# Four re-written step orders in a one-core S4-attention and feed-forward kernel: the same steps, another sequence on TensorE, DVE, GpSimd and ScalarE, other PSUM banks

## The chip, the cores and the metric

One core of one Trainium2 chip. The metric is device time of one execution in microseconds (us); a kernel is run several times and the median is taken.

## The reference, cut to what matters

Input x is 8 sequences of 256 tokens with 128 features (fp32). Attention is two causal convolutions along the 256 tokens, and a product over 8x8 head pairs:

```python
q, k, v = (jnp.einsum('bld,ed->bel', u, W) + b[None, :, None] for W, b in ...)
k = causal_conv(k, ssm_k_kernel) + ssm_k_D[:, None] * k       # by FFT of length 512
kv = k_heads[:, None] * v_heads[None, :]                      # per head: 8 x 8 products
y = causal_conv(kv, ssm_kernel) + kv * D
y = (q_heads * y).sum(axis=1)
x = layernorm(x + y @ Wo.T + bo)
h = silu(x @ w1.T * s1) * (x @ w2.T * s2)                     # 128 -> 512
h = gelu(h @ h1.T * s);  h = gelu(h @ h2.T * s)               # 512 -> 512, twice
x = layernorm(x + h @ w3.T * s3)                              # 512 -> 128
```

## The kernel before, in words

**Tiles.** The 16 tiles of 128 tokens form 4 chunks c of 4 tiles (512 columns). Chunks 0 and 1 hold the first 128 tokens of the sequences, 2 and 3 the second, so chunks 2 and 3 also need the products of 0 and 1.

**Steps.** The whole kernel is a list of small steps for each of four engines, written out in four strings (PE_ORDER line 53, DVE_ORDER 72, ACT_ORDER 86, POOL_ORDER 98) and parsed by steps_of (line 106). `a 0 1-3` means the steps a 0 1, a 0 2 and a 0 3. On TensorE `@5` gives the PSUM bank (2 KB a partition, 8 of them) that a step writes, `@57` the two banks of an up step. Each engine walks its list strictly in order; before each step it waits for semaphores that count the steps of a kind that are done. build turns "step X is the n-th of its kind" into the count to wait for (nth, line 123 on), so a changed order changes all counts by itself. Before it writes a bank, TensorE waits for the step that reads the bank's previous content (into, line 711). A step that stands behind a waiting one waits as well.

The steps, with the engine, the lines and what they wait for:

- TensorE: qkv t (tile t's k, v, q; lines 775, 777), spec, fwd c part and inv c r (the Fourier transform of k and its inverse; 784, 797; inv waits for GpSimd's add or addx), head c p (the convolution of two heads, waits for kv c p; one pair of fp32 matmuls for c below 2, line 812, two for c 2 and 3, lines 811 and 812), ytr, wo (828), x1tr, up c ob (w1 and w2 for 128 of the 512 hidden features; waits for x1l c), hid layer c ob (one 512x512 layer, 8 matmuls over hi and lo parts of the input, needs all four lo or lop of the layer before, one for each pair of matmuls), down, ztr; for the last chunk hidh half ob and downt half k, in halves. All of up, hid, down and hidh go through line 852.
- DVE: qkve t (adds the bias to tile t; 591), mul and mulx c i (spectrum times coefficients, near and far; 606), qy c p (product with q; 616), ys c p (sum over heads; 625), xbo c (x + bo, both in SBUF; 633), res, bn (644 on), x1l, gate (659), lo (rounding rest of a hidden block; 665), w3s, zres, zbn, nrm1 (second normalisation; each is followed by a store of its unit on the SP queue, 370).
- ScalarE: xrev, spe, k2 c (copies inv's result out of its bank; 482), wsum, wround and wflag (weights rounded to fp32r, and a test whether the rounding lost anything), yT, nrm, x1h, act (Silu for layer 0, Gelu for 1 and 2; 532), hi (552), z, acth.
- GpSimd: add and addx c r term (401, 414), kv c p (products of k and v; 426), lop (as lo, on GpSimd, for two of four blocks of layer 0; 432), rs and zrs (inverse roots; 392, 394).

**What orders the work.** fwd c needs the four qkve of its chunk. mul and mulx free fwd's bank. add or addx need them, inv needs add or addx, k2 needs inv, kv needs k2, head needs kv. act uses a ring of 4 buffers that its lo or lop must have left 4 activations before. up 0 0 is the first step behind the branch on the weights' test. A store waits for its nrm1 and SP handles the stores in the order of the nrm1 in DVE_ORDER.

```python
                    elif old[0] == "fwd":
                        c, part = i
                        terms = (1, 2) if part else (0, 3)
                        pe.wait_ge(mul_ready, max(nth["mul", c, j] for j in terms))
                        if c < HALF:
                            pe.wait_ge(mulx_ready, max(nth["mulx", c, j] for j in terms))
```

Of the kernel before, what the change touches and what calls it, by code (L numbers as in the profile page):

```python
# [989 lines left out]
```

## Time and profile before

| | |
|---|---|
| median of 3 runs | 174.63 us (174.58 to 175.46) |
| span of the profiled execution, first to last instruction (the profile shows no other time of it) | 173.0 us |
| busy: TensorE matmul, DVE, ScalarE, GpSimd | 164.4, 125.0, 99.4, 79.8 us |
| granted TensorE clock, mean | 0.995 |
| DMA | 9.51 MB, nearly all in the first 30 us |

Times in the rows count from the start of the span. Matmuls overlap each other, so the distance from one start to the next is what a matmul costs, and a shown duration has a tail of some 0.16 us more. The profile names lines, not steps; the n-th instruction of a line on an engine is the n-th step of its kind in that engine's list, so every start can be given its step.

### The profile page before, as it was taken

Reading aid. Unit: us, or ns where it says so; the run is one execution under the profiler, and the core shown is the slowest. Engines: PE = TensorE matmul, PEld = TensorE weight load, DVE = VectorE, ACT = ScalarE, POOL = GpSimd, SP = SyncE. Lnnn points to the kernel's source line nnn. Section 1 sums busy time; section 2 is a strip of 40 time slices with the busy share of each in tenths; the row PEclk is TensorE's granted clock in tenths of the full one; section 3 lists DMA queues with packets and bytes.
Section 4 is the critical chain, followed back from the end, with each engine's and each line's share of the span. In section 5 each row is a group of like instructions: output and inputs, shape, how many; then the busy total and the mean of one; then the engine's idle time right before and its main releaser. Section 6 shows DMA issues by size and latency. Waiting matters only on the chain.

```text
span 173.0 us, 2538 instructions
## 1 busy us (share of the span) xinstructions
PE 164.4 (95%) x790; PEld 132.8 (77%) x790; DVE 125.0 (72%) x258; ACT 99.4 (57%) x163; POOL 79.8 (46%) x88
## 2 busy tenths in 40 slices
...
DMA packets 8271, 9.51 MB, mean 55 GB/s; under 512 B 896, under 2 KB 6336, under 8 KB 8256
## 3 DMA queue, kind: packets, MB, share of 16 engines
...
q10 hardware_dynamic: 432, 0.45, 0.8%
q8 instruction: 9, 0.15, 0.4%
...
## 4 chain that ended last, share of the span: by engine, by line
PE 72%; POOL 13%; DVE 5%; issue 5%; ACT 2%; POOLq 1%; DVEq 0%; ACTq 0%
PE psum L852 44%; PE psum L812 9%; PE psum L811 6%; POOL kv0a L426 5%; POOL xs_b L414 4%; POOL xs_a L414 3%; PE psum L888 2%; PE psum L903 2%; PE psum L828 2%; PE psum L777 1%; DVE prod_a L606 1%; DVE xs_a L606 1%; DVE tok L591 1%; PE psum L797 1%; PE psum L775 1%
## 5 line engine op out<-in xcount | busy, mean ns | idle before, releaser
L852 PE MATMUL psum<-hidden,wr 128*128 128x512 f32 (+1 forms) x312 | 67.6, 372 | 0.0
L852 PEld LDWEIGHTS psum<-hidden,wr 128*128 128x128 f32 x312 | 54.2, 189 | 9.7
L665 DVE TENSOR_TENSOR hidden<-ring,hidden 128x512 fp32r<-128x512 f32 x36 | 27.0, 764 | 23.3 <-ACT hidden L552 23.3
L532 ACT ACTIVATE ring<-psum,scales 128x512 f32<-128x512 f32 x44 | 29.8, 688 | 18.7 <-PE psum L852 18.3
L552 ACT ACTIVATE hidden<-ring 128x512 fp32r<-128x512 f32 x44 | 26.7, 630 | 2.7 <-DVE ring L659 2.2
L426 POOL TENSOR_TENSOR kv<-tok,k 128x512 f32<-128x512 f32 x16 | 16.7, 1070 | 19.1 <-PE psum L812 16.8
L625 DVE TENSOR_REDUCE y<-qy 128x64 f32<-128x512 f32 x32 | 20.7, 672 | 0.1
L616 DVE TENSOR_TENSOR qy<-psum,tok 128x512 f32<-128x512 f32 x32 | 20.8, 676 | 0.0
L432 POOL TENSOR_TENSOR hidden<-ring,hidden 128x512 fp32r<-128x512 f32 x8 | 11.9, 1487 | 18.7 <-ACT hidden L552 18.7
L392 POOL TENSOR_SCALAR rstd<-mv 128x4 f32<-128x4 f32 (+1 forms) x9 | 2.5, 276 | 36.3 <-DVE mv L698 29.9
L812 PE MATMUL psum<-kv,toep 128*128 128x256 f32 x64 | 19.0, 379 | 0.0
L852 PE MATMUL psum<-x1T,wr 128*128 128x512 f32 x64 | 17.1, 407 | 0.2 <-ACT k L482 0.2
L852 PEld LDWEIGHTS psum<-x1T,wr 128*128 128x128 f32 x64 | 11.7, 188 | 2.9 <-ACT k L482 0.7
L812 PEld LDWEIGHTS psum<-kv,toep 128*128 128x128 f32 x64 | 12.2, 190 | 1.7
L659 DVE SCALAR_TENSOR_TENSOR ring<-psum,scales,ring 128x512 f32<-128x512 f32 x16 | 11.7, 744 | 2.1 <-ACT ring L532 2.1
L591 DVE TENSOR_TENSOR tok<-psum,bqkv 128x384 f32<-128x384 f32 x16 | 8.0, 550 | 5.6 <-PE psum L777 5.6
L482 ACT ACTIVATE k<-psum 128x512 f32<-128x512 f32 x4 | 2.4, 592 | 15.9 <-PE psum L797 15.9
L777 PE MATMUL psum<-wqkv,xTb 128*128 128x256 f32 x32 | 10.5, 412 | 0.0
L532 ACT ACT_TABLE_LOAD x8 | 10.3, 1283 | 0.1
L811 PE MATMUL psum<-kv0a,toep 128*128 128x256 f32 x32 | 9.5, 379 | 0.0
L811 PE MATMUL psum<-kv0b,toep 128*128 128x256 f32 x32 | 9.5, 379 | 0.0
L426 POOL TENSOR_TENSOR kv0a<-tok,k 128x512 f32<-128x512 f32 x8 | 9.3, 1188 | 0.0
...
## 6 DMA issues: line engine op xcount, KB each, us to landing
...
```

Source lines behind the costliest of these rows:

```text
L414: g.tensor_tensor(t, t, other, ALU.add if r or term == 1 else ALU.subtract)\
L426: g.tensor_tensor(kv_of(c, p).rearrange("p (n j i) -> p n j i", j=NH, i=NH), vs, ks, ALU.mult)\
L432: g.tensor_tensor(t[:, 1, b[2], :], ring_of(b), t[:, 0, b[2], :].bitcast(F32), ALU.subtract)\
L532: nc.scalar.activation(ring_of(b), src, func, scale=scale).then_inc(act_ready, 1)
L552: nc.scalar.activation(hidden[slot][:, 0, ob, :], ring_of(b), ACT.Copy).then_inc(hi_ready, 1)
L616: v.tensor_tensor(qy[:, n % 2].rearrange("p (n j i) -> p n j i", j=NH, i=NH), src.rearrange("p (n j i) -> p n j i", j=NH, i=NH), qs, ALU.m ...
L625: v.tensor_reduce(y[:, c % 2, :, p * PW:(p + 1) * PW], qy[:, n % 2].rearrange("p (b m n) -> p b m n", b=CT, m=PW), AX.X, ALU.add)\
L665: v.tensor_tensor(t[:, 1, b[2], :], ring_of(b), t[:, 0, b[2], :].bitcast(F32), ALU.subtract)\
L777: nc.tensor.matmul(out[:, 0:2 * P], xTb[:, t, :], wqkv[:, 0:2 * P], start=True, stop=True)\
L811: nc.tensor.matmul(head(out), t[:, P:], head(kv_of(c - HALF, p)), start=True, stop=False)
L812: ins = nc.tensor.matmul(head(out), t[:, 0:P], head(kv_of(c, p)), start=(c < HALF), stop=True)
L852: ins = nc.tensor.matmul(out, wt, xt, start=(i == 0), stop=(i == len(todo) - 1))
```

## The change

All four strings are replaced, and nothing else. The steps are the same ones, 144 on TensorE, 189 on DVE, 133 on ScalarE and 65 on GpSimd, each with the same instructions; only their sequence and TensorE's banks differ. The DMAs of the SP queue stay in their order. The diff, cut to the lines that the text below speaks of:

```diff
--- before.py
+++ after.py
 PE_ORDER = """
-    qkv 0 @0; qkv 1 @1; qkv 2 @2; qkv 3 @3; spec @4; fwd 0 0 @5; fwd 0 1 @6; qkv 4 @7; qkv 5 @0; qkv 6 @1; qkv 7
-    @2; qkv 8 @3; qkv 9 @4; qkv 10 @6; inv 0 0 @7; inv 0 1; fwd 1 1 @0; fwd 1 0 @1; qkv 11 @2; qkv 12 @3; qkv 13
-    @5; qkv 14 @7; head 0 0 @4; head 0 1 @6; fwd 2 0 @2; fwd 2 1 @3; wtest @5; head 0 2 @7; head 0 3 @4; head 0
-    4 @2; head 0 5 @5; head 0 6 @3; qkv 15 @6; inv 1 0 @7; inv 1 1; head 0 7 @4; fwd 3 0 @6; fwd 3 1 @7; head 1
-    0 @2; inv 2 0 @5; inv 2 1; head 1 1 @6; head 1 2 @7; head 1 3 @5; head 1 4 @3; ytr 0 @4; head 1 5 @2; head 1
...
-    4 @5; wo 1 @4; head 2 5 @6; up 0 0 @13; inv 3 0 @7; head 2 6 @0; head 2 7 @4; up 0 1 @13; inv 3 1; x1tr 1
-    @2; up 0 2 @57; up 0 3 @13; head 3 0 @6; head 3 1 @0; hid 1 0 0 @5; up 1 0 @74; up 1 1 @13; hid 1 0 1 @2;
...
-    @0; hid 2 1 1 @6; hid 2 1 2 @7; hid 2 1 3 @5; x1tr 3 @2; up 2 0 @41; up 2 1 @03; down 1 @6; up 2 2 @75; up 2
-    3 @14; ztr 1 @0; up 3 0 @36; up 3 1 @25; up 3 2 @71; up 3 3 @40; hid 1 2 0 @3; hid 1 2 1 @6; hid 1 2 2 @2;
-    hid 1 2 3 @5; hid 1 3 0 @1; hid 1 3 1 @7; hid 1 3 2 @3; hid 1 3 3 @0; hid 2 2 0 @4; hid 2 2 1 @6; hid 2 2 2
-    @2; hid 2 2 3 @5; hidh 0 0 @1; hidh 1 0 @7; down 2 @3; downt 1 0 @04; hidh 1 1 @6; ztr 2 @2; hidh 1 2 @5;
-    downt 1 1; hidh 1 3 @1; downt 1 2; hidh 0 1 @7; downt 1 3; hidh 0 2 @3; hidh 0 3 @6; downt 0 0 @25; downt 0
...
+    qkv 0 @6; qkv 3 @1; qkv 1 @5; qkv 2 @2; spec @0; fwd 0 0 @3; fwd 0 1 @5; qkv 8 @7; qkv 4 @2; qkv 9 @6; qkv 6 @0; qkv
+    10 @2; qkv 5 @1; qkv 7 @4; inv 0 0 @5; inv 0 1; fwd 1 1 @1; fwd 1 0 @0; qkv 11 @4; qkv 12 @6; qkv 14 @2; qkv 13 @5;
+    head 0 0 @3; fwd 2 0 @6; fwd 2 1 @3; head 0 3 @2; head 0 1 @4; head 0 5 @3; wtest @7; inv 1 0 @5; head 0 2 @7; qkv
+    15 @6; inv 1 1; head 0 6 @4; fwd 3 1 @7; head 0 4 @6; fwd 3 0 @5; head 1 0 @2; inv 2 0 @7; head 0 7 @3; inv 2 1;
...
+    3 @7; head 1 7 @3; head 2 1 @5; head 2 2 @4; x1tr 0 @3; ytr 1 @2; head 2 4 @6; wo 1 @2; head 2 6 @1; head 2 7 @0; up
+    0 0 @43; head 2 5 @2; up 0 1 @56; inv 3 0 @4; inv 3 1; up 0 3 @32; x1tr 1 @7; up 0 2 @56; head 3 0 @2; head 3 1 @4;
+    hid 1 0 1 @6; hid 1 0 0 @0; hid 1 0 2 @3; hid 1 0 3 @1; head 3 2 @3; ytr 2 @1; hid 2 0 0 @4; hid 2 0 1 @6; hid 2 0 2
...
+    1 @3; up 2 3 @46; up 2 2 @37; ztr 1 @1; up 3 0 @20; up 3 2 @45; up 3 1 @67; up 3 3 @10; hid 1 2 2 @2; hid 1 2 0 @5;
+    hid 1 2 1 @4; hid 1 2 3 @1; hid 1 3 3 @6; hid 1 3 0 @2; hid 1 3 2 @5; hid 1 3 1 @2; hid 2 2 0 @1; hid 2 2 3 @6; hid
+    2 2 2 @3; hid 2 2 1 @2; hidh 1 0 @5; hidh 1 1 @4; hidh 0 0 @7; hidh 1 2 @3; downt 1 0 @51; down 2 @6; hidh 1 3 @2;
+    downt 1 1-2; ztr 2 @0; hidh 0 3 @6; downt 1 3; hidh 0 1 @4; hidh 0 2 @0; downt 0 0 @25; downt 0 1-3
 DVE_ORDER = """
-    qkve 0-1; kk; qkve 2-3; mul 0 3; mul 0 1-2; mulx 0 2; mul 0 0; mulx 0 1; mulx 0 3; qkve 4-8; mulx 0 0; qkve
-    9-10; mulx 1 1; mul 1 0; mul 1 3; mul 1 1-2; qkve 11-14; qy 0 0; xbo 1; xbo 0; mul 2 0; mul 2 3; mul 2 2; ys
-    0 0; mul 2 1; qy 0 1-2; ys 0 1-2; qy 0 3; qkve 15; ys 0 3; qy 0 4-5; mulx 1 0; mul 3 0; mul 3 3; mul 3 1-2;
...
-    qy 1 6-7; ys 1 6-7; qy 2 0-1; ys 2 0; mulx 1 3; qy 2 2; x1l 0; mulx 1 2; res 1; xbo 2; bn 1; xbo 3; ys 2
-    1-2; gate 0 0 0; qy 2 3-4; ys 2 3-4; lo 0 0 0; gate 0 0 1; qy 2 5-6; ys 2 5; gate 0 0 2; qy 2 7; gate 0 0 3;
...
-    0-3; gate 0 2 0-1; x1l 3; gate 0 2 2; lo 0 2 0; gate 0 2 3; zres 1; gate 0 3 0; lo 0 2 2; zbn 1; lo 0 3 0;
-    gate 0 3 1-2; nrm1 1; gate 0 3 3; lo 0 3 2; lo 1 2 0-2; lo 1 3 0; lo 1 2 3; lo 1 3 1-3; lo 2 2 0-3; zres 2;
-    zbn 2; nrm1 2; zres 4; zbn 4; nrm1 4; zres 3; zbn 3; nrm1 3
+    qkve 0; kk; qkve 1-3; mul 0 3; mul 0 2; mul 0 1; qkve 4; mulx 0 3; mul 0 0; mulx 0 1-2; mulx 0 0; qkve 5; qkve 7;
+    qkve 6; qkve 10; qkve 9; qkve 8; mul 1 2; mulx 1 1; mul 1 0-1; qkve 11; mul 1 3; qkve 12; qy 0 0; qkve 14; mul 2
+    0-2; xbo 1; qkve 13; mul 2 3; qy 0 1; ys 0 0; xbo 0; qy 0 2; ys 0 1-2; qkve 15; qy 0 3; ys 0 3; mul 3 2; mul 3 1; qy
+    0 5; qy 0 4; ys 0 5; ys 0 4; mul 3 0; qy 0 6-7; ys 0 6; mul 3 3; ys 0 7; qy 1 0-1; ys 1 0-1; mulx 1 0; qy 1 3; res
...
+    mulx 1 3; x1l 0; res 1; qy 2 2; bn 1; ys 2 1-2; qy 2 3-4; ys 2 4; gate 0 0 0; ys 2 3; qy 2 5; ys 2 5; gate 0 0 1; lo
+    0 0 0; gate 0 0 3; xbo 3; gate 0 0 2; qy 2 7; lo 0 0 2; xbo 2; ys 2 7; qy 2 6; ys 2 6; qy 3 1; lo 1 0 1; qy 3 0; lo
...
+    1 3; gate 0 2 0-1; x1l 3; lo 0 2 0; gate 0 2 2-3; zres 1; gate 0 3 0; lo 0 2 2; gate 0 3 2; lo 0 3 0; lo 0 3 2; gate
+    0 3 1; gate 0 3 3; lo 1 2 0; lo 1 2 3; lo 1 2 2; lo 1 2 1; lo 1 3 0; zbn 1; lo 2 2 0; lo 1 3 1-3; nrm1 1; lo 2 2
+    1-3; zres 2; zbn 2; zres 4; zbn 4; nrm1 2; zres 3; zbn 3; nrm1 4; nrm1 3
 ACT_ORDER = """
...
-    hi 2 0 1; act 2 0 2; hi 2 0 2; act 0 1 0; act 2 0 3; act 0 1 1-2; hi 2 0 3; hi 0 1 0-2; nrm 2; z 0; act 0 1
...
-    2 0; act 0 2 3; hi 0 2 1; act 0 3 0; hi 0 2 2-3; act 0 3 1; hi 0 3 0; act 0 3 2-3; act 1 2 0; hi 0 3 1-3; hi
-    1 2 0; act 1 2 1-2; hi 1 2 1; act 1 2 3; hi 1 2 2; act 1 3 0; hi 1 3 0; hi 1 2 3; act 1 3 1; hi 1 3 1; act 1
...
...
+    yT 2; act 2 0 1; act 2 0 0; hi 2 0 1; hi 2 0 0; act 2 0 2; act 0 1 0; act 2 0 3; hi 2 0 2; act 0 1 2; hi 2 0 3; nrm
...
+    hi 2 1 1; hi 2 1 3; act 0 2 0-1; z 1; x1h 3; hi 0 2 0; act 0 2 2-3; hi 0 2 1-2; act 0 3 0; hi 0 2 3; act 0 3 2; hi 0
+    3 0; act 0 3 1; hi 0 3 2; hi 0 3 1; act 0 3 3; act 1 2 2; hi 0 3 3; hi 1 2 2; act 1 2 0; hi 1 2 0; act 1 2 3; act 1
...
 POOL_ORDER = """
-    add 0 1; add 0 0; addx 2 1 0; addx 2 0 0; kv 0 0-1; add 1 0; kv 0 2-6; add 1 1; addx 2 1 1; kv 0 7; addx 2 1
-    2; addx 2 0 1; kv 1 0; addx 2 0 2; kv 1 1-7; kv 2 0-3; rs 0; kv 2 4-7; addx 3 0 0-2; addx 3 1 0-1; rs 1;
-    addx 3 1 2; kv 3 0-2; lop 0 0 1; lop 0 0 3; kv 3 3-7; rs 2; lop 0 1 1; lop 0 1 3; zrs 0; rs 3; lop 0 2 1;
-    lop 0 2 3; zrs 1; lop 0 3 1; lop 0 3 3; zrs 2; zrs 4; zrs 3
+    add 0 1; add 0 0; addx 2 1 0; addx 2 0 0; kv 0 1; kv 0 0; kv 0 3; add 1 0-1; kv 0 5; kv 0 2; addx 2 1 1; kv 0 7; kv
+    0 6; addx 2 0 1; kv 0 4; kv 1 0; addx 2 0 2; addx 2 1 2; kv 1 1; kv 1 3; kv 1 2; kv 1 4-5; kv 2 0; kv 1 6-7; kv 2 3;
+    addx 3 0 0; kv 2 1-2; rs 0; kv 2 4-7; addx 3 1 0; addx 3 0 1; addx 3 1 1; rs 1; addx 3 0 2; addx 3 1 2; kv 3 0-1;
...
+    lop 0 2 3; lop 0 3 1; lop 0 3 3; zrs 1-2; zrs 4; zrs 3
```

## Rows read from the trace of the kernel before

**Rows 1.** The page: busy us of TensorE, share of the span, instructions.
```profile
PE 164.4 (95%) x790; PEld 132.8 (77%) x790; DVE 125.0 (72%) x258; ACT 99.4 (57%) x163; POOL 79.8 (46%) x88
```

**Rows 2.** The page: the chain that ended last, by engine.
```profile
PE 72%; POOL 13%; DVE 5%; issue 5%; ACT 2%; POOLq 1%; DVEq 0%; ACTq 0%
```

**Rows 3.** Busy us of PE, PEld, DVE, ACT, POOL in each stretch; clock, DMA share, GB/s.
```profile
28.00:40.00 12.00, 11.16 (x39) 6.73 (x38) 12.00 (x21) 2.59 (x5) 12.00 (x12) 1.00 0.14 38
40.00:64.00 24.00, 24.00 (x125) 20.96 (x124) 24.00 (x52) 6.10 (x11) 22.96 (x23) 1.00 0.00 1
64.00:70.00 6.00, 5.70 (x25) 3.77 (x24) 5.01 (x9) 5.48 (x12) 3.54 (x5) 1.00 0.00 1
70.00:160.00 90.00, 90.00 (x440) 76.09 (x439) 59.10 (x119) 68.15 (x110) 24.43 (x25) 1.00 0.02 7
```

**Rows 4.** The chain in order of time (start, us), then one timeline row of TensorE.
```profile
13.67 0.60 DVE xs_a L606
16.06 2.32 DVE tok L591 x5
20.30 2.06 POOL kv0a L426 x2
40.01 3.45 PE psum L812 x16
...
131.63 10.16 PE L852 MATMUL psum<-hidden,wr 128*128 128x512 f32 x44
```

**Rows 5.** Timeline of TensorE, 26 to 31.5 us: start, us, what [idle before, releaser].
```profile
26.40 1.99 PE L812 MATMUL psum<-kv0a,toep 128*128 128x256 f32 x8
29.10 2.57 PE L812 MATMUL psum<-kv0a,toep 128*128 128x256 f32 x10 [0.70 <-DVE prod_a L606]
```

**Rows 6.** Timeline of TensorE at 37 us, and of GpSimd at 19 us.
```profile
36.89 1.03 PE L812 MATMUL psum<-kv0b,toep 128*128 128x256 f32 x4
38.06 1.96 PE L797 MATMUL psum<-xs_a,idft 128*128 128x512 f32 x4
...
19.06 1.29 POOL L414 TENSOR_TENSOR xs_a<-xs_a 128x512 f32<-128x512 f32 x1 [1.57 <-DVE xs_a L606]
```

**Rows 7.** Timeline of TensorE, 62.9 to 69.6 us.
```profile
64.40 1.27 PE L852 MATMUL psum<-x1T,wr 128*128 128x512 f32 x4
65.74 1.13 PE L797 MATMUL psum<-xs_b,idft 128*128 128x512 f32 x2
...
67.06 0.71 PE L852 MATMUL psum<-x1T,wr 128*128 128x512 f32 x2
68.00 1.67 PE L852 MATMUL psum<-x1T,wr 128*128 128x512 f32 x6 [0.23 <-ACT k L482]
```

**Rows 8.** Timeline of DVE and GpSimd around the first two xbo, 24.6 to 27.8 us.
```profile
25.28 1.00 DVE L633 TENSOR_TENSOR tok<-tok,bo 128x512 f32<-128x512 f32 x1
26.20 1.55 DVE L633 TENSOR_TENSOR tok<-tok,bo 128x512 f32<-128x512 f32 x1
...
24.64 1.09 POOL L426 TENSOR_TENSOR kv0a<-tok,k 128x512 f32<-128x512 f32 x1
25.67 1.53 POOL L426 TENSOR_TENSOR kv0a<-tok,k 128x512 f32<-128x512 f32 x1
```

**Rows 9.** Timeline of GpSimd (lop 0 3 3) and DVE (lo 1 2 0), 137 to 140 us.
```profile
137.46 1.75 POOL L432 TENSOR_TENSOR hidden<-ring,hidden 128x512 fp32r<-128x512 f32 x1
137.98 1.78 DVE L665 TENSOR_TENSOR hidden<-ring,hidden 128x512 fp32r<-128x512 f32 x1
```

**Rows 10.** Timeline of ScalarE at 91 us: a table load and act 0 1 0.
```profile
91.29 1.28 ACT L532 ACT_TABLE_LOAD   x1
92.58 0.69 ACT L532 ACTIVATE ring<-psum,scales 128x512 f32<-128x512 f32 x1
```

**Rows 11.** Timeline of DVE at the end: zres 3, released by the last downt.
```profile
167.11 0.49 DVE L680 TENSOR_TENSOR tok<-psum,tok 128x128 f32<-128x128 f32 x2 [0.54 <-PE psum L888]
```

33 lines of the change are left out of this document (17 added, 16 removed).

## The prediction, made before the changed kernel was run

> **What bounds the kernel now.** I read the page's busy times first: TensorE is busy 95% of the span [rows 1]. The chain that ended last is 72% TensorE, 13% GpSimd [rows 2]. The table by stages says where TensorE has no work: 0.84 us are missing between 28 and 40 us, 0.30 between 64 and 70, nothing between 40 and 64 or 70 and 160 [rows 3]. In the same table DVE and GpSimd are full from 28 to 40, and DVE to 64. So TensorE bounds the kernel, and a new order of the same instructions cannot shorten its work; it can remove its gaps, or open new ones. From 40 us on nothing that is late on TensorE is ever made up, except inside the gap at 64 to 70. The whole question is a balance of gaps. Durations are from the profiled execution, whose only time shown is its span, 173.0 us; the median of the three runs is 174.63, 1.6 above, and I add my difference to that median. The measurement can tell 0.5%, 0.87 us, from no change.
>
> **The prices.** From the chain in order of time: a DVE multiply or reduce of 512 columns holds DVE 0.60 us; a bias addition of one qkv tile 2.32/5 = 0.46; a kv product 1.03 on GpSimd; a head of c 0 or 1 four matmul passes over 256 columns, 3.45/4 = 0.86 on TensorE, as long as an inv or a fwd (1,024 columns of passes as well), a qkv tile with 768 such columns 0.65; an exact product (10.16 - 0.38)/43 = 0.2275, a hid step eight of them, 1.82 [rows 4]. Heads of c 2 and 3 cost twice those of 0 and 1.
>
> **Gaps that go.** (a) Now head 0 2 starts at 26.40 and head 0 4 at 29.10: two heads of 0.86 in 2.70, 0.97 lost, waiting for DVE's mul 2 0 and 2 3, which stand behind two long xbo. The ten matmuls after it take 2.57 where 9 x 0.216 + 0.38 = 2.32 would do: 0.25 more [rows 5]. The new order runs mul 2 0 to 2 before both xbo and gives TensorE qkv 15 and inv 1 in that place: 1.22 us go. (b) inv 2 0 starts 1.17 after head 1 0, whose work is 0.86; it waits for addx 2 0 2 [rows 6]. GpSimd stood idle before addx 2 0 0 because mulx 0 0 came after five qkve; it now comes before them, and GpSimd starts kv 0 about 1.1 us sooner. 0.31 goes. (c) Around 64 us up 0 1 waits for a gate, inv 3 1 for addx 3 1 2, and up 0 2 for k2 3 to leave its bank. inv 3 1 starts at 65.74 though up 0 1's matmuls, seen to end at 65.67, let an unhindered successor start 0.16 before that end, 0.23 lost, and its two passes show 1.13 where two of 0.43 and a tail of 0.16 are 1.02, 0.1; the eight matmuls from 67.06 to 69.67 take 2.61, where eight of 0.2275 and the last one's tail are 2.15 [rows 7]: 0.8 in all. In the new order two heads more (2 6, 2 7) stand before up 0 0, rs 1 stands before addx 3 0 2, and up 0 2 no longer uses inv 3's bank. My walk through the four lists has addx 3 1 2 ending 0.5 us before TensorE asks for it and gate 0 0 3, kv 3 0 just in time for head 3 0. 0.8 goes. Together 2.33.
>
> **The gap that comes.** fwd 3 1 needs qkve 15, which DVE's new list puts behind xbo 1, mul 2 3, qy 0 1, ys 0 0, xbo 0, qy 0 2 and two ys. What TensorE has to do first: from the state it has at 26.40 now, four heads, two inv, one qkv (0.65): 3.45 + 1.73 + 0.65, so it is ready at 32.25. DVE: xbo 1 starts at 25.28 now [rows 8]; three mul come before it (1.8), qkve 13 leaves (0.46), fwd 2 1 is waited for (0.25): 26.85. An xbo has two operands in SBUF, and its length depends on GpSimd: xbo 1 ends at 26.28, 0.55 after the kv that was running when it began (24.64 + 1.09 = 25.73); xbo 0 ends at 27.75, 0.55 after the next (27.20), and that later kv takes 1.53 instead of 1.09 [rows 8]. So an xbo takes 0.55 when GpSimd is between operations, up to 1.6 when it comes just too late. In the new order GpSimd's kv 0 2 ends at 26.8 and addx 2 1 1 waits for mul 2 2 at 26.9: xbo 1 slips in, 0.55. Then 0.46 + 3 x 0.60 bring xbo 0 to 29.65, 0.1 after kv 0 6 began: 1.5. Three operations (1.8) and qkve 15 (0.55): 33.45. TensorE waits 1.25 us. Bounds: xbo 0 just in time, 0.2; both long, 2.0. I take 1.25 because both starts hang on the same DVE instructions. Nothing queued behind fwd 3 1 helps, TensorE's queue is in order; its users mul 3 2, 3 1 then run 35 to 36, before inv 2 0 at 37. A first small gap of 0.1 comes before fwd 2 0, which now waits for qkve 12.
>
> **Late small gaps.** After 70 us I find four places without slack. up 2 2 now waits for z 1 to leave bank 3: 0.1. lo 0 1 2 on DVE and lop 0 1 3 on GpSimd start together before hid 1 1 1; the loser comes about 0.3 late, half likely: 0.1. The third is the largest. hi 0 3 3 is put behind act 1 2 2, and so behind the load of Gelu's table and that activation; lop 0 3 3 follows. Now lop 0 3 3 ends at 139.21, and hid 1 3 0, the fifth hid step after 131.63, starts at 131.63 + 32 x 0.2275 = 138.9 and wants it for its seventh matmul at 140.3, 1.1 of slack. In the new order I get hi 0 3 3 ending at 139.0 to 139.7, and lop 0 3 3 at 140.3 to 141.0, since lo 0 2 2 and lop 0 2 3 also collide, and a loser takes 1.78, three times the DVE operation of [rows 4], as lo 1 2 0 does now [rows 9]: 0.45 with the wait of hid 1 2 2 for lo 0 2 2. The last steps, hidh and downt, are redistributed with 0.3 or more to spare at each acth, and the end of TensorE still releases zres 3 [rows 11]. But nrm1 2 is moved behind zbn 4, so two stores reach the SP queue 2.7 and 2.4 us later, the middle one 1.1 us before the last; 0.1. Bounds for all four: 0 (every tie won) and 1.6 (0.1 for z 1, 0.3 for lo, 1.1 if hi 0 3 3's chain is a whole lop late, 0.1 for the stores); taken 0.75.
>
> Against this change speaks a rule on ScalarE's tables. Both orders switch between Silu and Gelu eight times. Between act 2 0 2's copy and act 0 1 0 the profile has a load of 1.28 us, and the activation starts 1.29 after the load did [rows 10]; I used 1.3, which leaves up 1 1 0.15 and head 3 5 1 us. The Trainium skill (ScalarE: Activation LUTs, What ACT_TABLE_LOAD costs) says that each switch costs about 2.66 us, a drain of 1.38 beside the load. By it, an estimate from that page, up 1 1 and hid 1 3 3 would each come some 1.3 us later. The row shows no such drain, and the sum goes by the row.
>
> **Sum.** -2.33 + 1.25 + 0.1 + 0.75 = -0.23 us: 174.63 - 0.23 = **174.4**.
>
> **Rivals.**
> *A, the gaps go and nothing comes back* (0.24). If xbo 0 finds GpSimd between two operations, fwd 3 1 waits 0.2 to 0.6 instead of 1.25; for it speaks that the tie is within 0.1 us, against it that GpSimd then delays kv 0 6 by 0.46 and kv 0 4 with it, so at most 0.6 of the 1.05 is kept. With it the late ties won (0.2 instead of 0.75): -0.23 - 0.6 - 0.55 = -1.4, 173.25; with one of the two about 173.8.
> *B, ends on the other side: the chain hi 0 3 3, lop 0 3 3* (0.17). Place: ScalarE's queue at 133 to 140 us, where act 0 3 1, hi 0 3 1, act 0 3 3, the table load and act 1 2 2 stand in line before hi 0 3 3, and DVE's gate 0 3 1 is put behind two lo that wait on ScalarE in turn. Every 0.1 us that this chain is later than I have it delays hid 1 3 3 by 0.1, and all the rest. It decides from 1.1 us of further lateness. Two collisions of DVE with GpSimd (1.1 each [rows 9]) and the table load falling after the wait give 1.6: -0.23 + 1.6 = +1.4, 176.0. For it: three engines take turns with no slack. Against: a single collision is worth 1.1 only if it falls at the start of a lop.
> *C, TensorE isn't paced by these waits* (0.04): the gap at 32 us moves work that is waited for anyway, the end stays where it is, 174.6. Against it, every start in [rows 5] fits a release.
> My forecast has the remaining 0.55.
>
> **How the numbers follow.** Likeliest 174.4, its own range 173.9 to 175.0. Range: low from A with most of it, 173.3; high from B with most of it, 175.8. Faster by over 0.5% (below 173.76): most of A and a corner of the forecast, 0.27. Slower by over 0.5% (above 175.50): most of B and a little of the forecast, 0.18. Between: 0.55.
>
> **What would show it.** In the new profile: no idle before the heads of c 0 at 28 to 31 us; a TensorE gap of about 1.2 us that ends at 33.5 released by DVE's tok (the bias addition); inv 2 0 at about 37; up 0 1 to head 3 0 without a gap, head 3 0 near 68.5 instead of 69.5; then TensorE unbroken but for tenths at 126, 132 and 140; its last matmul near 166.8 instead of 167.07. xbo 1 short, xbo 0 about 1.5. It would be wrong if the gap before fwd 3 1 is under 0.6 or over 1.8, if a gap of over 0.5 opens after 70 us, or if the tail after the last matmul (5.9 us of span now) grows by over 0.5.

## The result, and the profile after

The changed kernel took 177.11 us (median of 4 runs, 176.81 to 177.94) against 174.83 for the kernel before beside it: ratio 1.013, 95% interval 1.010 to 1.016. It is slower by 2.3 us; the forecast was 174.4, and the top of its range 175.8.

The changed kernel's page, from its first lines (span; busy us with share and instructions; then the start of the chain that ended last):

```profile
span 175.1 us, 2539 instructions
...
PE 165.9 (95%) x790; PEld 132.4 (76%) x790; DVE 126.1 (72%) x258; ACT 97.4 (56%) x163; POOL 78.1 (45%) x88
...
PE 84%; DVE 6%; DMA 3%; issue 2%; ACTq 1%; ACT 1%; POOLq 0%; DVEq 0%; POOL 0%
```

TensorE is still busy for 95% of the span: against [rows 1], span and busy time rose together. A busy time hides short waits: behind the wait at 107 us, shown further down, the first matmul has 0.50 us instead of 0.39, and the one ahead of the wait runs on for its tail. The number of matmuls in a stretch says more. The changed kernel by stages (busy us and instructions of PE, PEld, DVE, ACT, POOL; clock, DMA share, GB/s):

```profile
28.00:40.00 12.00, 10.99 (x42) 6.95 (x40) 11.97 (x20) 3.38 (x5) 12.00 (x11) 1.00 0.09 31
40.00:64.00 24.00, 23.97 (x123) 20.69 (x122) 23.49 (x52) 8.91 (x15) 21.18 (x24) 1.00 0.00 1
64.00:70.00 6.00, 6.00 (x26) 4.11 (x26) 5.28 (x9) 4.78 (x10) 3.87 (x4) 1.00 0.01 1
70.00:160.00 90.00, 89.56 (x430) 74.05 (x429) 60.38 (x118) 65.83 (x109) 23.87 (x25) 1.00 0.02 7
```

Between 64 and 70 us the gap of [rows 3] is gone (6.00 against 5.70). Between 70 and 160 us ten matmuls fewer were issued in the same 90 us, 430 against 440; at 0.2275 us each, a little over 2 us.

**Lateness.** To place the loss I gave every TensorE step its start, and took off the first start and what the steps before it cost from start to start when nothing holds them (qkv 0.655, fwd, inv and heads of c 0 and 1 0.865, heads of c 2 and 3 1.73, up 0.92, hid and down 1.82, hidh 0.955, wo 0.89, the transposes and downt 0.44, spec 1.36). What is left is how late TensorE is. It grows only where TensorE waits.

| stretch | before | changed | lost by the change | forecast |
|---|---|---|---|---|
| to head 0 0 (23 us) | 0 to 1.78 | 0 to 2.22 | +0.44 | 0 |
| 23 to 38 us | to 3.42 | to 3.86 | 0.00 | -0.18 |
| 38 to 62 us | to 3.38 | to 4.33 | +0.51 | 0 |
| 62 to 70 us | to 4.23 | to 4.49 | -0.69 | -0.80 |
| behind 70 us | to 4.30 | to 6.35 | +1.79 | +0.65, stores +0.1 |
| sum | | | +2.05 | -0.23 |

The span grew by 2.1 us, so the table holds all of it. The loss behind 70 us has four places: up 1 2 (0.37, and 0.08 at the next head), hid 1 1 0 (0.60), up 2 2 and ztr 1 (0.26), and hid 1 2 0, hid 1 3 0 and hid 2 2 0 (0.20, 0.12, 0.09): 1.72 of 1.79. A wait that falls inside a step shows at the start of the next one: the 0.60 us lie inside hid 1 1 1, ahead of its fifth matmul, which needs lo 0 1 2. The two largest, in the changed kernel's timeline of TensorE (start, us, what [idle before, releaser]):

```profile
94.82 1.16 PE L853 MATMUL psum<-x1T,wr 128*128 128x512 f32 x4 [0.21 <-ACT ring L533]
...
107.24 3.02 PE L853 MATMUL psum<-hidden,wr 128*128 128x512 f32 x12 [0.23 <-DVE hidden L666]
```

The timeline of ScalarE under the first, then DVE's lo 2 0 1 and lo 2 0 0 (two instructions in one row, the first of 0.66 us):

```profile
92.69 1.28 ACT L533 ACT_TABLE_LOAD   x1 [1.27 <-DVE hidden L666]
93.99 0.69 ACT L533 ACTIVATE ring<-psum,scales 128x512 f32<-128x512 f32 x1
...
91.96 1.26 DVE L666 TENSOR_TENSOR hidden<-ring,hidden 128x512 fp32r<-128x512 f32 x2
```

up 1 2 takes the bank that act 2 0 3 reads. act 2 0 3 needs a slot of the ring of four, and that slot is held until DVE's lo 2 0 1, which the change put behind res 2 and bn 2 (it ends at 92.62). The load of Gelu's table starts 0.07 after that end, not before. So wait and load stand one behind the other: from the end of act 0 1 0 to the start of act 2 0 3 pass 2.56 us instead of the 1.31 that a load alone makes. In the kernel before, act 2 0 3 needs the slot that lo 2 0 0 frees, at 88.35, long before the load.

Under the second, DVE and GpSimd; then the same pair of steps for chunk 2, 27 us later; then that pair in the kernel before:

```profile
105.49 1.69 DVE L666 TENSOR_TENSOR hidden<-ring,hidden 128x512 fp32r<-128x512 f32 x1
...
105.35 1.28 POOL L433 TENSOR_TENSOR hidden<-ring,hidden 128x512 fp32r<-128x512 f32 x1 [0.33 <-ACT hidden L553]
...
132.50 1.68 DVE L666 TENSOR_TENSOR hidden<-ring,hidden 128x512 fp32r<-128x512 f32 x1
...
132.32 1.30 POOL L433 TENSOR_TENSOR hidden<-ring,hidden 128x512 fp32r<-128x512 f32 x1 [0.32 <-ACT hidden L553]
...
130.98 0.68 DVE L665 TENSOR_TENSOR hidden<-ring,hidden 128x512 fp32r<-128x512 f32 x1
...
131.05 1.77 POOL L432 TENSOR_TENSOR hidden<-ring,hidden 128x512 fp32r<-128x512 f32 x1 [0.35 <-ACT hidden L552]
```

lo 0 1 2 on DVE starts 0.14 us behind lop 0 1 3 on GpSimd and ends 0.54 behind its end: it takes 1.69 us instead of 0.68. In chunk 2 the same (0.18 behind, 0.55 behind its end). Before the change DVE's lo 0 2 2 started 0.07 ahead of lop 0 2 3 and took 0.68, and the GpSimd operation took 1.77 instead of 1.30. Whichever is second pays.

### The profile page after: what moved, and what is told of

It is laid out like the page before. It is cut to its first block, busy times and chain, and to the rows that moved or that the text cites. A ratio compares the mean times of both kernels' runs of the same rounds, so it can differ in the third digit from the quotient of the medians.

```text
span 175.1 us, 2539 instructions
## 1 busy us (share of the span) xinstructions
PE 165.9 (95%) x790; PEld 132.4 (76%) x790; DVE 126.1 (72%) x258; ACT 97.4 (56%) x163; POOL 78.1 (45%) x88
## 3 DMA queue, kind: packets, MB, share of 16 engines
HBM read 8.23 MB, written 1.07 MB: 53 GB/s over the span
## 4 chain that ended last, share of the span: by engine, by line
PE 84%; DVE 6%; DMA 3%; issue 2%; ACTq 1%; ACT 1%; POOLq 0%; DVEq 0%; POOL 0%
PE psum L853 42%; PE psum L813 14%; PE psum L812 7%; PE psum L785 4%; PE psum L798 4%; DMA kd<-in_kd 3%; PE psum L778 3%; DVE hidden L666 2%; PE psum L829 2%; PE psum L889 2%; PE psum L776 2%; DVE qy L617 1%; PE psum L821 1%; PE psum L842 1%; ACT ring L533 1%
## 5 line engine op out<-in xcount | busy, mean ns | idle before, releaser
L617 DVE TENSOR_TENSOR qy<-psum,tok 128x512 f32<-128x512 f32 x32 | 21.4, 682 | 3.0 <-PE psum L813 2.5
L433 POOL TENSOR_TENSOR hidden<-ring,hidden 128x512 fp32r<-128x512 f32 x8 | 10.7, 1343 | 24.5 <-ACT hidden L553 24.5
L427 POOL TENSOR_TENSOR kv<-tok,k 128x512 f32<-128x512 f32 x16 | 17.4, 1102 | 3.7 <-ACT k L483 2.1
L853 PE MATMUL psum<-x1T,wr 128*128 128x512 f32 x64 | 18.1, 415 | 0.2 <-ACT ring L533 0.2
L395 POOL TENSOR_TENSOR rstd<-rstd,halves 128x4 f32<-128x4 f32 (+1 forms) x9 | 9.0, 997 | 0.7
L785 PE MATMUL psum<-tok,spec 128*128 128x512 f32 x16 | 8.1, 615 | 1.0 <-issue 1.0
```

What stands on the lines that cost most here:

```text
L427: g.tensor_tensor(kv_of(c, p).rearrange("p (n j i) -> p n j i", j=NH, i=NH), vs, ks, ALU.mult)\
L617: v.tensor_tensor(qy[:, n % 2].rearrange("p (n j i) -> p n j i", j=NH, i=NH), src.rearrange("p (n j i) -> p n j i", j=NH, i=NH), qs, ALU.m ...
L785: nc.tensor.matmul(out, dft[:, part * P:(part + 1) * P], tok[:, c, 0, :], start=True, stop=True)\
L853: ins = nc.tensor.matmul(out, wt, xt, start=(i == 0), stop=(i == len(todo) - 1))
```

## The experiments

All rewrite only the order strings, so no computation is left out. The kernel before took 174.6 to 174.9 us each time it ran beside them; times are medians, and a ratio is that to the kernel before, with its 95% interval. Each starts from the changed kernel unless said otherwise.

### Which half loses the time

```diff
 the four orders, cut near 70 us: changed kernel ahead of the cut, kernel before behind it
-PE   ... x1tr 1 @7; up 0 2 @56; head 3 0 @2; head 3 1 @4; hid 1 0 1 @6; hid 1 0 0 @0; ...
+PE   ... x1tr 1 @7; up 0 2 @56; head 3 0 @6; head 3 1 @0; hid 1 0 0 @5; up 1 0 @74; ...
```

> The changed kernel's orders up to about 70 us, and from there on those of the kernel before. Theory 'the loss lies in the second half': the first half of the change costs 4.49 - 4.23 = 0.26 us of TensorE's lateness (0.44 of it in the first 10 us), so 174.8 + 0.2 = 175.0 us, within 0.5 us of the kernel before. Rival 'the halves are coupled': 176.0 to 177.1 us. If the 0.44 us at the front was the chance of one execution's loads, 174.5 us.

Measured 177.7 us, ratio 1.017 (1.010 to 1.024): beyond the rival's range too, and by a cause of its own. head 3 0 waited for bank 6, which was still with gate 0 0 2; TensorE was idle for 2.0 us, until 72.28. And in the profiled execution (179.5 us) the wait cost more than its length, as its stages show:

```profile
66.00:72.00 6.00, 4.27 (x18) 2.52 (x16) 5.35 (x7) 4.55 (x9) 3.89 (x4) 1.00 0.00 1
...
74.00:77.00 3.00, 3.00 (x8) 2.34 (x8) 3.00 (x5) 0.10 (x1) 3.00 (x3) 0.50 0.00 0
77.00:79.00 2.00, 2.00 (x10) 1.67 (x10) 2.00 (x4) 0.00 (x0) 1.79 (x2) 1.00 0.00 0
```

The granted clock was 0.50 from 74 to 77 us, the lower of TensorE's two levels (1.2 instead of 2.4 GHz): 8 matmuls in 3 us, where the next 2 us hold 10. Of the four executions, two had a mean granted clock of 0.985 and took 178.3 and 179.5 us, two had 0.992 and 0.995 and took 177.1 and 176.9; so it was not lowered as much in each. From hid 1 0 0 to the end its lateness grew only from 8.56 to 8.92. I renamed the banks and moved the cut on by a few steps, behind head 3 1:

```diff
-PE   ... head 3 0 @6; head 3 1 @0; hid 1 0 0 @5; up 1 0 @74; up 1 1 @13; hid 1 0 1 @2; ...
+PE   ... head 3 0 @2; head 3 1 @4; hid 1 0 0 @7; up 1 0 @36; up 1 1 @50; hid 1 0 1 @1; ...
```

> The changed kernel's orders up to about 73 us (TensorE up to head 3 1, DVE up to lo 0 0 2, ScalarE up to hi 0 0 2, GpSimd up to lop 0 0 3), and from there on those of the kernel before, this time with the PSUM banks behind the seam renamed so that each step takes a bank that is free by then (the first graft lost 2.3 us before head 3 0, whose bank 6 was still held by gate 0 0 2, and 1.0 us before hid 1 0 0). Theory 'the loss lies in the second half': its TensorE shows almost no waits behind the seam, and the time is 175.0 us, within 0.4 of the kernel before. Rival 'the halves are coupled': new waits behind the seam that neither kernel has, 176 us or more.

Measured 177.4, 179.7 and 180.0 us, ratio 1.023 (1.013 to 1.034); a fourth execution took 434.8 us, and I can't say why. The seam was bad again:

```profile
76.32 0.97 PE L860 MATMUL psum<-hidden,wr 128*128 128x512 f32 x3 [3.15 <-DVE x1T L661]
```

Bank 7 had been x1tr 1's, and is free only when DVE's x1l 1 has read it. Here too the clock fell behind the gap (0.59 and 0.55 from 77 to 79 and 79 to 81 us). A cut across bank assignments is an edit of its own. The third:

```diff
-PE   ... hid 1 0 0 @7; up 1 0 @36; up 1 1 @50; hid 1 0 1 @1; ...
+PE   ... hid 1 0 0 @3; up 1 0 @65; up 1 1 @07; hid 1 0 1 @1; ...
-DVE  ... lo 0 0 2; xbo 2; qy 2 6; x1l 1; ys 2 6; ...
+DVE  ... lo 0 0 2; x1l 1; qy 2 6; ys 2 6; ... lo 1 0 3; xbo 2; ...
```

> The second graft mended: its hid 1 0 0 stood for 3.3 us for bank 7, which x1l 1 frees, and x1l 1 stood in DVE's row where the changed kernel has it. Now hid 1 0 0 takes bank 3, x1l 1 follows lo 0 0 2 as in the kernel before, and xbo 2 stands behind lo 1 0 3, where GpSimd is idle. Theory 'the loss lies in the second half': no waits behind the seam but one of up to 0.5 us before hid 1 0 0 (for lo 0 0 2 and lop 0 0 3), so 175.0 us (174.6 to 175.5). Rival 'the halves can't be joined without loss': 176 us or more.

Measured 174.71 us over 10 runs, ratio 0.9992 (0.9969 to 1.0015). The changed first part costs nothing that can be measured. Then the other way round. A cut at up 0 3 would leave this graft standing still for ever: TensorE's head 3 0 would wait for bank 2, which DVE's x1l 1 frees, and x1l 1 stands in the changed order behind qy 3 1, which waits for head 3 1. So it is the kernel before up to head 3 1 and the changed kernel behind it, banks renamed (2 to 6, 4 to 0, 6 to 5, 0 to 7, 3 to 4, 5 to 3, 7 to 2; 1 stays):

```diff
-PE   (before)  ... head 3 1 @0; hid 1 0 0 @5; up 1 0 @74; ...
+PE             ... head 3 1 @0; hid 1 0 1 @5; hid 1 0 0 @7; hid 1 0 2 @4; ...
```

> The other graft: the orders of the kernel before up to about 73 us (TensorE up to head 3 1, DVE up to lo 0 0 2, ScalarE up to hi 0 0 3, GpSimd up to lop 0 0 3), and from there on those of the changed kernel, with its PSUM banks renamed to those that are free at the seam. Theory 'the second part alone loses the time': the waits before up 1 2 (0.45), hid 1 1 0 (0.6), up 2 2 (0.28) and hid 1 2 0 (0.2) stand as in the changed kernel, 174.8 + 1.8 = 176.6 us (176.2 to 177.1). Rival 'it loses only behind its own first part': 175.2 us or less.

Measured 176.57, ratio 1.011 (1.006 to 1.016). The stage behind 70 us, first of this graft, then of the one above:

```profile
70.00:160.00 90.00, 89.56 (x429) 73.89 (x429) 57.54 (x116) 65.20 (x108) 22.68 (x25) 1.00 0.02 7
```

```profile
70.00:160.00 90.00, 90.00 (x439) 76.12 (x438) 61.67 (x119) 68.40 (x110) 25.10 (x25) 1.00 0.02 7
```

The changed second part has its 429 matmuls behind either first part, the old one its 439. Lateness behind head 3 1 grew by 1.88 us in this graft and by 0.13 in the other. The loss is in the second part, by itself.

### Which steps of the second part

```diff
-DVE  ... res 2; bn 2; lo 2 0 1; lo 2 0 0; gate 0 1 0; ... qy 3 6; lo 0 1 2; ...
+DVE  ... lo 2 0 1; lo 2 0 0; res 2; bn 2; gate 0 1 0; ... lo 0 1 2; qy 3 6; ...
-ACT  ... act 0 3 0; hi 0 2 3; act 0 3 2; ...
+ACT  ... act 0 3 0; act 0 3 2; hi 0 2 3; ...
```

> The changed kernel with four steps moved back: on DVE lo 0 1 2 ahead of qy 3 6 (away from GpSimd's lop 0 1 3), lo 2 0 1 and lo 2 0 0 ahead of res 2 (so that ScalarE's act 2 0 3 no longer waits for them), on ScalarE hi 0 2 3 behind act 0 3 2 (so that lo 0 2 2 and lop 0 2 3 fall apart). Theory 'these three places are where the time goes': the waits before hid 1 1 0 (0.60), up 1 2 (0.45) and hid 1 2 0 (0.20) go, so 177.1 - 1.25 = 175.9 us (175.6 to 176.2). Rival 'DVE as a whole is the bound behind 70 us, and the waits only show where it is late': the waits reappear within some steps, 176.6 to 177.1 us.

Measured 175.82 us, ratio 1.005 (1.001 to 1.010), as the first theory had it. The waits before up 1 2 and hid 1 1 0 are gone, and 1.3 us with them. The third move only traded: lo 0 2 2 took 0.68 instead of 1.68, but lop 0 2 3 started behind hi 0 2 3's new place and hid 1 2 0 waited 0.25 for it. The first two moves alone, each its own kernel:

```diff
 m1_lo20
-DVE  ... res 2; bn 2; lo 2 0 1; lo 2 0 0; ...
+DVE  ... lo 2 0 1; lo 2 0 0; res 2; bn 2; ...
 m2_lo012
-DVE  ... qy 3 6; lo 0 1 2; ...
+DVE  ... lo 0 1 2; qy 3 6; ...
```

> One of late3's moves alone: the changed kernel with DVE's lo 2 0 1 and lo 2 0 0 ahead of res 2. Theory 'the table load starts only when the ring's slot is free': act 2 0 3 stands 1.31 us behind the step before it instead of 2.56, the wait before up 1 2 (0.37 and 0.08) goes, 177.1 - 0.45 = 176.7 us, and the other waits stand. Rival 'swallowed by the wait before hid 1 1 0': that grows to 1.0 us and the time stays 177.1.

Measured 176.44 (ratio 1.0076, 1.0044 to 1.0108). Its ScalarE, at the place shown above:

```profile
91.40 1.28 ACT L540 ACT_TABLE_LOAD   x1
92.69 0.69 ACT L540 ACTIVATE ring<-psum,scales 128x512 f32<-128x512 f32 x1
```

No idle time stands before the load, the wait before up 1 2 is gone, and the one before hid 1 1 0 is 0.62, as in the changed kernel: not swallowed.

> Another of late3's moves alone: the changed kernel with DVE's lo 0 1 2 ahead of qy 3 6. Theory 'lo 0 1 2 lost to lop 0 1 3, and one step was late by it': it takes 0.7 to 1.2 us instead of 1.69 and ends over 1 us earlier, the wait of 0.6 before hid 1 1 0 goes, 177.1 - 0.6 = 176.5 us. Rival 'another step holds hid 1 1 0 too' (lop 0 1 3 itself or the ring): 0.3 us or more of it stays, 176.8 to 177.1.

Measured 176.31 (1.0086, 1.0056 to 1.0117). Its DVE and GpSimd:

```profile
104.50 0.87 DVE L673 TENSOR_TENSOR hidden<-ring,hidden 128x512 fp32r<-128x512 f32 x1
...
105.16 1.36 POOL L440 TENSOR_TENSOR hidden<-ring,hidden 128x512 fp32r<-128x512 f32 x1 [0.34 <-ACT hidden L560]
```

lo 0 1 2 starts before lop 0 1 3 and wins; the wait before hid 1 1 0 fell from 0.60 to 0.09, the one before up 1 2 stayed at 0.37. Each move is worth about the wait that its trace lost (0.45 and 0.51 by the traces, 0.67 and 0.80 by the medians); 177.11 less the gains of the two (0.67 and 0.80) is 175.6, near late3's 175.82.

Then the other side of the table load: the wait put into the kernel before.

```diff
-DVE  (before)  ... ys 3 2; lo 2 0 0; lo 2 0 1; lo 2 0 2; res 2; bn 2; ...
+DVE            ... ys 3 2; lo 2 0 1; lo 2 0 2; res 2; bn 2; lo 2 0 0; ...
```

> The kernel before with one step moved, DVE's lo 2 0 0 from 87.7 us to behind bn 2 (it ends at about 95.0 there), so that ScalarE's act 2 0 3 waits for it, as it does in the changed kernel. Theory 'a table load starts only after its step's waits': the load runs from 95.1 to 96.4 and act 2 0 3 starts at 96.4 instead of 94.6; up 1 3, hi 2 0 3 and down 0 become late by 0.3 to 1.2 us, 175.2 to 176.0 us. Rival 'the load runs beside the wait' (as the prediction took it): act 2 0 3 starts at 95.1, inside the slack of 1.5 us of up 1 3, and the time is 174.8.

Measured 175.77 over 10 runs, ratio 1.0063 (1.0039 to 1.0087). The load and the activation stand where the first theory put them, lo 2 0 0 having ended at 95.02, and the rival's start of act 2 0 3 at 95.1 is ruled out:

```profile
95.09 1.28 ACT L540 ACT_TABLE_LOAD   x1 [1.89 <-DVE hidden L673]
96.39 0.69 ACT L540 ACTIVATE ring<-psum,scales 128x512 f32<-128x512 f32 x1
```

TensorE's starts show where it was paid: some 0.5 us before up 1 3 and 0.6 inside hid 1 1 0, which waits for lop 0 1 3 at the end of the delayed row on ScalarE. One step moved on an engine that is busy 72% of the time costs 1.05 us (against 174.72), though it adds no work.

### Two attempts at the small waits

```diff
 late5: late3 without its ScalarE move, and
-DVE  ... zres 1; gate 0 3 0; lo 0 2 2; ...      -ACT ... act 0 2 0; act 0 2 1; z 1; ...
+DVE  ... lo 0 2 2; zres 1; gate 0 3 0; ...      +ACT ... act 0 2 0; z 1; act 0 2 1; ...
```

> The changed kernel with five steps moved, all behind 85 us: on DVE lo 0 1 2 ahead of qy 3 6, lo 2 0 1 and lo 2 0 0 ahead of res 2, lo 0 2 2 ahead of zres 1; on ScalarE z 1 ahead of act 0 2 1. Against late3 the wait before hid 1 2 0 should go, which there stayed (lop 0 2 3 itself had become late with hi 0 2 3), since lo 0 2 2 now ends before lop 0 2 3 starts, and the wait of 0.19 before up 2 2, whose bank z 1 holds. Theory 'each wait stands by itself': 175.82 - 0.25 - 0.28 = 175.3 us. Rival 'DVE has no room behind 120 us': the waits come back before hid 1 3 0, 175.8 us.

Measured 177.08 (1.013, 1.010 to 1.016): worse than late3 by 1.26, which neither theory had. z 1 ahead of act 0 2 1 made gate 0 2 1 late, and gate 0 2 1 holds the other bank of up 2 2, which therefore ran 1.00 us longer; up 3 3 lost 0.64 more. The same without z 1's move:

```diff
 late4: late3 without its ScalarE move, and
-DVE  ... zres 1; gate 0 3 0; lo 0 2 2; ...
+DVE  ... lo 0 2 2; zres 1; gate 0 3 0; ...
```

> The changed kernel with four steps of DVE moved: lo 0 1 2 ahead of qy 3 6, lo 2 0 1 and lo 2 0 0 ahead of res 2, lo 0 2 2 ahead of zres 1; ScalarE's order is the changed kernel's. late5 was this and z 1 ahead of act 0 2 1, and lost 1.0 us before ztr 1 and 0.64 before up 3 3. Theory 'that was z 1's move alone' (it made act 0 2 1, gate 0 2 1 and so bank 7 of up 2 2 late by 0.7 us): without it 175.82 - 0.25 = 175.6 us, with no wait before hid 1 2 0 or hid 1 2 2. Rival 'lo 0 2 2 ahead of zres 1 costs it' (it ran 1.19 us beside lop 0 2 1 and delays gate 0 3 0): the wait before up 3 3 stays, 176.2 us or more.

Measured 176.57 (1.0117, 1.0087 to 1.0148), the rival's side. Its TensorE:

```profile
127.92 3.01 PE L860 MATMUL psum<-x1T,wr 128*128 128x512 f32 x12
131.78 1.30 PE L860 MATMUL psum<-x1T,wr 128*128 128x512 f32 x4 [0.86 <-DVE tok L695]
```

up 3 3 takes bank 1, ztr 1's, and zres 1 frees it. With lo 0 2 2 (1.37 us there) ahead of it, zres 1 ended at 131.64; in m1_lo20 it ended at 131.27, and TensorE ran 1.05 later there, which makes 130.2. The move won nothing, 0.22 before hid 1 2 2 in place of 0.20 to 0.25 before hid 1 2 0, and up 3 3 lost 1.02.

```diff
 all7: late4, and on DVE
-     qkve 0; kk; qkve 1-3; ... mul 2 3; qy 0 1; ys 0 0; xbo 0; qy 0 2; ys 0 1-2; qkve 15; ... ys 1 4; qy 1 6; ys 1 5; qy 1 7; ...
+     qkve 0-2; kk; qkve 3; ... mul 2 3; qy 0 1; ys 0 0; xbo 0; qkve 15; qy 0 2; ys 0 1-2; ... ys 1 4; ys 1 5; qy 1 6; qy 1 7; ...
```

> late4 and four more moves on DVE: kk behind qkve 2 instead of qkve 0 (the row of DVE's steps waited for kd's landing at 8.4 us with three additions behind it, 0.25 us before fwd 0 0), qkve 15 behind xbo 0 (0.2 us by the run of it alone), and ys 1 5 ahead of qy 1 6 and qy 1 7 ahead of ys 1 6, so that no step stands right behind the one it depends on (two pauses of 0.10 us, and 0.23 us before head 2 4). Theory 'the small waits add up': 175.6 - 0.25 - 0.2 - 0.2 = 174.95 us, no slower than the kernel before by more than 0.3 us. Rival 'the early ones are swallowed by the next wait of DVE's row': 175.4 us or more.

Measured 177.52, but the four executions lie at 175.75 (the profiled one) and 177.5 to 178.3; none reaches the 174.95 of the first theory. In the profile the waits before fwd 0 0 and head 2 4 are gone (0.08 and none are left), the one before fwd 3 1 came back as 0.19 before head 0 4 and 0.97 before head 1 1, and late4's wait before up 3 3 is in it. What costs some 2 us in the other three is not in it, and stays open. The same early moves, without qkve 15's, on the third graft:

```diff
 g3_plus: g3_after_then_before, and on DVE
-     qkve 0; kk; qkve 1-3; ... ys 1 4; qy 1 6; ys 1 5; qy 1 7; ...
+     qkve 0-2; kk; qkve 3; ... ys 1 4; ys 1 5; qy 1 6; qy 1 7; ...
```

> The third graft (first part of the changed kernel, second part of the kernel before; 174.71 us) with the early moves of all7 that its trace bore out: DVE's kk behind qkve 2 (fwd 0 0 stood 0.08 us there instead of 0.25), ys 1 5 ahead of qy 1 6 and qy 1 7 ahead of ys 1 6 (the 0.23 and 0.07 us before head 2 4 and wo 1 were gone). Theory 'these waits are costs of their own in a part where nothing else is late': 174.71 - 0.17 - 0.30 = 174.25 us, 0.2 to 0.4% under the kernel before. Rival 'swallowed': 174.7 us.

Measured 175.16 us over 12 runs, ratio 1.0023 (1.0006 to 1.0039): no gain, rather a small loss. The waits before head 2 4 and wo 1 are gone from its trace, but kk now stands behind qkve 2, which there ended at 8.72, while kd had landed at 8.0; spec started at 9.10 instead of 8.56. Which load is late differs between executions by some tenths, and the order that is best for one is not for another.

### The gap before fwd 3 1, and DVE's row

```diff
-DVE  ... xbo 0; qy 0 2; ys 0 1-2; qkve 15; qy 0 3; ...
+DVE  ... xbo 0; qkve 15; qy 0 2; ys 0 1-2; qy 0 3; ...
```

> The changed kernel with DVE's step qkve 15 moved from ahead of xbo 1 and xbo 0 to right behind xbo 0, as fwd 3 1 waits for xbo 0. Theory 'the gap before fwd 3 1 is a cost of its own': its 1.17 us goes and nothing takes its place, 177.1 - 1.1 = 176.0 us. Rival 'DVE's row of steps paces TensorE from 28 to 60 us': the same work is done by DVE before head 1 1 (which waits for qy 0 6), so the gap appears again ahead of it, and the time is 176.8 to 177.1 us.

Measured 176.74 (1.0104, 1.0063 to 1.0146), within 0.4 of the changed kernel. TensorE's gap moved from fwd 3 1 to head 1 1:

```profile
32.81 1.10 PE L792 MATMUL psum<-tok,spec 128*128 128x512 f32 x2
...
40.09 2.18 PE L820 MATMUL psum<-kv0b,toep 128*128 128x256 f32 x9 [0.82 <-DVE qy L624]
```

Between 24 and 60 us DVE runs with hardly a pause in either kernel (36.0 of 36 us before, 35.0 after), and TensorE takes its banks back from DVE's qy. Putting one DVE step forward puts the others back.

```diff
-DVE  (before)  ... xbo 1; xbo 0; mul 2 0; mul 2 3; mul 2 2; ys 0 0; mul 2 1; qy 0 1; ...
+DVE            ... xbo 1; mul 2 0; mul 2 3; mul 2 2; ys 0 0; mul 2 1; xbo 0; qy 0 1; ...
```

> The kernel before with one move, DVE's xbo 0 (1.55 us, at 26.2) behind mul 2 1, so that the multiplications that free head 0 4's bank come 1.5 us earlier: its gaps of 1.22 us at 29 to 31 us go, as the prediction had it for the change. The prediction's own theory (what a wait costs is saved when it goes): 174.8 - 1.2 = 173.6 us. Rival 'DVE's row of steps paces TensorE up to 60 us': new waits of about the same sum follow until 56 us, and the time is 174.4 to 174.9 us.

Measured 174.44 over 10 runs, ratio 0.9999 (0.998 to 1.0018): nothing won, as the rival said, but for another reason. The gap moved one head on:

```profile
26.36 2.86 PE L820 MATMUL psum<-kv0a,toep 128*128 128x256 f32 x12
30.10 1.97 PE L820 MATMUL psum<-kv0a,toep 128*128 128x256 f32 x8 [0.88 <-ACT wflag L505]
```

head 0 5 takes wtest's bank, and ScalarE's wflag, which reads it, stands behind three wround of 1.36 us until 29.96. In the kernel before it had stood there too, at 30.14, under the gap of head 0 4. Two waits lay in one place, and I had priced the one that the rows named.

```diff
-DVE  ... ys 0 0; xbo 0; qy 0 2; ys 0 1-2; qkve 15; ... ys 0 7; qy 1 0; qy 1 1; ys 1 0; ...
+DVE  ... ys 0 0; qkve 15; qy 0 2; ys 0 1-2; ... ys 0 7; xbo 0; qy 1 0; qy 1 1; ys 1 0; ...
```

> The changed kernel with DVE's xbo 0 (1.56 us) moved from 30.3 us to behind ys 0 7 (42.5 us), and qkve 15 moved ahead to behind ys 0 0; DVE does the same work before ytr 1 (55 us), but 1.5 us less before fwd 3 1, head 1 1 and ytr 0. Theory 'DVE's row of steps paces TensorE up to 60 us': no wait before fwd 3 1 and head 1 1, but one of about 0.9 to 1.1 us at ytr 1 or the heads before it, and 176.5 to 177.0 us in all. Rival 'a single order of steps is at fault': 177.1 - 1.2 = 175.9 us.

Measured 182.1 us (1.044, 1.039 to 1.049), outside both theories. xbo 0 took 4.60 us. DVE, then GpSimd:

```profile
41.98 4.60 DVE L641 TENSOR_TENSOR tok<-tok,bo 128x512 f32<-128x512 f32 x1
...
42.91 2.10 POOL L434 TENSOR_TENSOR kv0b<-tok,k 128x512 f32<-128x512 f32 x2
44.96 1.07 POOL L434 TENSOR_TENSOR kv<-tok,k 128x512 f32<-128x512 f32 x1
49.64 1.27 POOL L422 TENSOR_TENSOR xs_b<-xs_b 128x512 f32<-128x512 f32 x1 [3.61 <-DVE xs_b L614]
```

GpSimd's kv run on at 1.07 us each, undisturbed, until a step that has to wait; DVE ends 0.55 us behind the last of them (46.03). DVE's steps with an operand in PSUM kept their 0.68 us beside such kv. TensorE stood idle for 3.8 us meanwhile, and behind that its clock fell as in the first graft (0.59 from 48 to 51 us), so the 5 us lost are more than xbo 0's own 3.9. To test the pause, xbo 0 went one group further back:

```diff
-DVE  (xbo_late)  ... ys 0 7; xbo 0; qy 1 0; qy 1 1; ys 1 0; ...
+DVE              ... ys 0 7; qy 1 0; qy 1 1; xbo 0; ys 1 0; ...
```

> As xbo_late, but xbo 0 stands one group of DVE's steps later, behind qy 1 1 (it starts at about 43.1 instead of 42.0 us). In xbo_late it took 4.60 us, beside four of GpSimd's kv steps that ran back to back at 1.07 us each, and ended 0.55 us after the last of them. Theory 'DVE waits for GpSimd's first pause, however long GpSimd's row is': xbo 0 ends again at about 46.6 us, so it takes 3.5 us here. Rival 'it is let in at the next boundary of two GpSimd steps' (as at 26 to 31 us in all the kernels, where it took 1.55 us): it takes 1.5 to 1.7 us, and the time is near 177 us.

Measured 179.64 (four executions, at 177.4, 179.1, 180.2 and 180.8). The profiled one is that of 179.1:

```profile
42.98 3.40 DVE L641 TENSOR_TENSOR tok<-tok,bo 128x512 f32<-128x512 f32 x1
```

It began 1.0 us later and ended at 46.38, again 0.55 behind GpSimd's last kv of the row (44.74 + 1.09 = 45.83). So the first theory held: DVE waited for GpSimd's first pause. Why at 26 to 31 us and at 73 us, in the kernels before and after, the same operation is let in at the next boundary and GpSimd's own step is stretched instead ([rows 8]: 1.53 for 1.09), these runs don't tell.

## Why the prediction was wrong

**The bound** held: TensorE paces the kernel in both, and the loss is a sum of its waits.

**Late small gaps** is the term that failed and made the sign wrong: taken 0.75 us, bounds 0 to 1.6, measured 1.79, and 1.88 where the changed second part runs alone behind the old first part (r1). The prediction's own sign of an error, a gap of over 0.5 us behind 70 us, came up at hid 1 1 0. Part by part:

- **lo 0 1 2 and lop 0 1 3**, taken at 0.1 ("the loser comes about 0.3 late, half likely"), was a wait of 0.60. The loser was DVE, and it was 1.0 late, not 0.3: the size of a lost tie was wrong, and not only its chance. For hi 0 3 3's chain the prediction had used the right size, 1.1 [rows 9].
- **up 1 2**, 0.45, was put at nothing. The step that failed is the table load costed at 1.3 us "which leaves up 1 1 0.15 and head 3 5 1 us": it counted the load alone, without act 2 0 3's wait for its ring slot ahead of it, and res 2 and bn 2 now stand before the lo that frees the slot. m1_lo20 and m3_before_lo200 show that wait and load add up.
- **z 1** came out at 0.26 for 0.1.
- **hi 0 3 3's chain** with its collision came out at 0.41 for 0.45. So the forecast sized it right, and the 1.6 us on top of it that rival B needs did not come. That B's 176.0 is the nearest of the predicted times to 177.11 is luck.
- **The stores** cost nothing: from TensorE's end to the span's end both kernels take the same 6 us.

**Gaps that go, (a) and (b), and the gap that comes** were right in size: the waits before head 0 4 and inv 2 0 went, and 1.17 us came before fwd 3 1 (forecast 1.25; at 34.19 instead of 33.45). The stretch from 23 to 38 us came out at 0.00 instead of -0.18, since small waits that I had not written down took the rest, 0.07 to 0.10 us each before fwd 2 0, fwd 2 1 and head 0 4. But the reading of [rows 5], that 1.22 us are what two long xbo cost, was wrong: the gap named "DVE" had ScalarE's wflag behind it (b_xbo), and in that stretch DVE has no pause, so that a wait removed comes back as another (qkve15).

**(c)** was right: -0.69 for a forecast of -0.80. One of its terms is not: eight products of 0.2275 and a tail of 0.16 make 1.98 us, not 2.15, and the three waits would add up to 0.96. The lateness in this stretch was 0.85 before the change and 0.16 after it.

**Not in the sum at all**: +0.44 to 23 us and +0.51 from 38 to 62. In the first, kk is now ahead of three additions (0.25 before fwd 0 0 in this trace), and the rest is the loads, which land some tenths earlier or later from one execution to the next (kd between 7.79 and 8.85 us in the traces of this study). In the second, head 2 4 waited 0.23 for qy 2 0, and three steps 0.07 to 0.09 each. With the 0.69 won later they make +0.26 in this one execution. By g3's interval the first part as a whole is worth between 0.5 us less and 0.3 us more.

The rule of the Trainium skill that I weighed (ScalarE: Activation LUTs, What ACT_TABLE_LOAD costs) gives a load of about 1.28 us, and 2.66 with a drain. The trace agrees with the load and shows no drain ahead of it: in the changed kernel, as before, the load starts 0.02 us behind the activation ahead of it where nothing is waited for, and its own activation 1.30 behind the load's start. What the trace does show is that the load follows the wait.

The collisions fit the Trainium skill's page SBUF — State Buffer (SBUF: two separate sides), by which DVE and GpSimd share a pair of ports as an exclusive lock and whichever starts first keeps it for its whole instruction. The pairs at 105 and 132 us agree. The 4.60 us beside four kv go further than the page, for there DVE would have to lose the pair again at each boundary.

**The best kernel** of the study, g3, is 174.71 us against 174.82: no difference that can be told. Of the change's two halves one is neutral and one costs 1.8 us. late3 gives 1.3 of them back; its waits before up 2 2, ztr 1 and hid 1 2 0 remain.
